# Cross-attention and mixture of experts on one core: ScalarE's row normalisation moved behind its value copies, GpSimd's part of each step rearranged

## The chip, the cores and the metric

One NeuronCore of a Trainium2 chip. The metric is the device time of one execution in microseconds (us), median of several. A NeuronCore has TensorE (matrix products, PE in the profile), VectorE (DVE), ScalarE (ACT), GpSimd (POOL), SyncE (SP, here only for transfers) and 16 DMA engines. Each engine runs its own instructions in order; they meet only at semaphores.

## The reference

x is 32 x 64 x 128 (2048 tokens of width 128), the context has the same shape.

```
a   = layernorm(x)
x   = x + attention(q = a Wq + bq, k = ctx Wk + bk, v = ctx Wv + bv, 16 heads of 8) Wo + bo
n   = layernorm(x)
logits = n @ router_w.T + router_b;  the two best of 8 experts, weights = softmax of their logits
out = n + sum over both experts e of weight * (gelu(n @ w1[e].T + b1[e]) @ w2[e].T + b2[e])
x   = x + layernorm(out) * ln_w + ln_b
```

## The kernel before, in words

The kernel has three stages: the attention with routing, the experts, and the last combination. The change lies in the first, and in what TensorE does between the first and the second.

**The attention stage** takes the 2048 tokens as 16 pairs of sequences (128 rows each, PAIRS). It is a pipeline written out by hand: step v works on pair v in one part, on pair v - 1 in another, and so on to pair v - 6; there are 22 steps (PAIRS + LAST_STAGE). Every engine has its own function `step(v, v0)` with its instructions in the order of the text; `runs(v0, lag)` says whether pair v - lag exists. So the order within an engine's step decides what waits behind what.

- GpSimd (lines 374 to 402): normalises pair v + 1 (`normalise`, lines 338 to 347: x times rstd into xr, a wait for it, plus nmr into xh), adds the output bias to the input of pair v - 2 (`residual`, 349 to 352), takes the second normalisation's variance from VectorE for pair v - 4 and makes veps, nmean, rstd (a power of -0.5) and nmr (387 to 392), in steps 4 to 11 subtracts the half-precision part of one expert's weights (`low_part`, 354 to 361, w_lo), in step 2 fills a blank tile, and scatters the finished rows of some pair (`scatter`, 363 to 372, two indirect DMAs a pair; the table SCATTERS says which pair in which step: one a step, two in steps 11 and 15, the last pair in step 22). Scatters need the slot numbers (pos_ready) and both copies of the row (x2_kept).
- VectorE (459 to 528): weights the attention output (469), statistics and aggregate of pair v - 4's row (476, 482), the two best experts of pair v - 6 (479, 485) and, for the steps in BATCHES, `choose`; then the maximum over the scores of pair v - 1 (491), the low parts of q and k of pair v (495, 497), the four block products qbd (501), the reciprocal (514), the attention's result (518), the logits (525), `place`.
- ScalarE (561 to 595): copies the turned xh (565), doubles the row of pair v - 5 (568, x2_kept), exponential (571), high parts of q and k (`queries_keys`, 548 and 549), the normalised row of pair v - 4 (577, needs nmr of GpSimd), the copy of the values (`values`, 558), the turned columns (585), the half-precision weights (591), the turned maxima nmT (595).
- TensorE (678 to 734): turns xh (691); from step 16 to 20 FILL_TAIL fills (695, products of a zero tile, whose results nobody reads); turned scores of pair v - 2 (`turned_scores`, 639 and 646); projections of pair v (656 to 658); turns the row (702) and the attention output (705); scores of pair v - 1 (`scores`, 624); products with the values (684), around `slots_before` (counts of the chosen experts, 72 to 76); turns the maxima (723, needs nmax, and the value copies, which share its bank); output projection (726) and logits (732). pv_ps after the last of them releases VectorE.
- SyncE loads the context, the experts' weights and writes the blank rows.

**Between the stages** VectorE makes a table of tiles (938 to 969), SyncE reads the first rows of the tiles from it (876) and, when all 32 scatters have landed (rows_out), loads sorted rows of 128 (884). TensorE has GAP_FILL fills in its queue (739), then waits for the table and the rows (1131).

**The experts' stage** has 39 tiles of 128 rows: turn (1131), split (993, 995), three products for each quarter of w1 (1144 to 1146), gelu on ScalarE (1100), eight instructions with w2 (1157), addition (1013), scatter (912). Then comes the combination (1053 to 1109).

Of the kernel before, what the change touches and what calls it, by code (L numbers as in the profile page):

```python
# [12 lines left out]
P = 128  # L13
D = 128
# [17 lines left out]
    ROW_AT.append(ROW_AT[-1] + width)  # L32
ROW_WIDTH = ROW_AT[-1]
WARM = 10
FILL_TAIL = 6

HEADS_COVERED = 4
CHUNK = 4
# [12 lines left out]
            19: (12,), 20: (13,), 21: (14,), 22: (15,)}  # L51
SLOT_AT = 408
TOTAL_AT = SLOT_AT + 3 * EXPERTS
GAP_FILL = 16
SCALE = float(HD) ** -0.5
EPS_IN = 1e-5

# [32 lines left out]
def xattn_moe_kernel(nc, x, ctxT, w4, consts, bo, w_ffn, rows, cols, b1, out):  # L90

    with ExitStack() as stack:
        def sb(name, shape, dt=F32):
            return stack.enter_context(nc.sbuf_tensor(name, shape, dt))
# [49 lines left out]
        nmr = sb("nmr", [P, PAIRS])  # L145
        nmean = sb("nmean", [P, PAIRS])
        xh = [sb(f"xh{i}", [P, D]) for i in range(SLOTS)]
        xr = [sb(f"xr{i}", [P, D]) for i in range(SLOTS)]
        cols_sb = [sb(f"cols_sb{i}", [P, 3, P]) for i in range(SLOTS)]
        r_b = row_sb[:, ROW_AT[2]:ROW_AT[3]]  # L150
        r_w = col_sb[:, P:P + EXPERTS]
# [1 line left out]
        blank = sb("blank", [P, REGION // P, ROW])  # L153
        count8 = row_sb[:, ROW_AT[5]:ROW_AT[5] + EXPERTS]
        before16, ones16 = consts16[:, 0, :], consts16[:, 1, :]
        nmean2 = [sb(f"nmean2_{i}", [P, 1]) for i in range(SLOTS)]
        nmr2 = [sb(f"nmr2_{i}", [P, 1]) for i in range(SLOTS)]
        raw2 = [sb(f"raw2_{i}", [P, 6]) for i in range(SLOTS)]
        mv2 = [sb(f"mv2_{i}", [P, 2]) for i in range(SLOTS)]
# [41 lines left out]
        bvo_sb = sem("bvo_sb")  # L201
        res_ready = sem("res_ready")
        xh_ready = sem("xh_ready")
        xr_ready = sem("xr_ready")

        xT_ps = sem("xT_ps")
        xT_sb = sem("xT_sb")
# [27 lines left out]
        blank_ready = sem("blank_ready")  # L235
        blank_in = sem("blank_in")
        marks_ready = sem("marks_ready")
        nmean2_ready = sem("nmean2_ready")
        top_ready = sem("top_ready")
        top_i_ready = sem("top_i_ready")  # L240
        consts_ready = sem("consts_ready")
# [73 lines left out]
        def _(pool):  # L315
# [21 lines left out]

            def normalise(v, s, reused):
                at = bass.ds(v, 1)
                g.tensor_tensor(xr[s][:], x_sb[:, at, :].rearrange("p a d -> p (a d)"),  # L340
                                rstd[:, at].to_broadcast([P, D]), ALU.mult).then_inc(xr_ready, 1)
                if reused:
                    pool.wait_ge(xT_ps, v - (SLOTS - 1))
                    pool.nop()
                pool.wait_ge(xr_ready, v + 1)
                pool.nop()
                g.tensor_tensor(xh[s][:], xr[s][:], nmr[:, at].to_broadcast([P, D]), ALU.add).then_inc(xh_ready, 1)

            def residual(v):
                at = bass.ds(v, 1)  # L350
# [23 lines left out]
            def step(v, v0, steady=False):  # L374
                if v + 1 < PAIRS:
                    normalise(v + 1, (v + 1) % SLOTS, v + 1 >= SLOTS)
                    if 1 <= v0 < 1 + PAIRS // CHUNK - 1:
                        rstd_of(v0 - 1 + 1)
                if runs(v0, 2, steady):
                    if v0 == 2:  # L380
                        pool.wait_ge(bvo_sb, 1)
                    residual(v - 2)
                if runs(v0, 4, steady):

                    s = (v0 - 4) % SLOTS
                    pool.wait_ge(mv2_ready, v - 3)
                    g.tensor_scalar(veps2[s][:], mv2[s][:, 1:2], EPS_IN, 1.0, ALU.add, ALU.mult).then_inc(veps2_ready, 1)
                    g.tensor_scalar(nmean2[s][:], mv2[s][:, 0:1], -1.0, 1.0, ALU.mult, ALU.mult).then_inc(nmean2_ready, 1)
                    pool.wait_ge(veps2_ready, v - 3)
                    g.tensor_tensor(rstd2[s][:], veps2[s][:], half[:, 0:1], ALU.pow).then_inc(nmean2_ready, 1)  # L390
                    pool.wait_ge(nmean2_ready, 2 * v - 6)
                    g.tensor_tensor(nmr2[s][:], nmean2[s][:], rstd2[s][:], ALU.mult).then_inc(rstd2_ready, 1)  # L392
                if 0 <= v - 4 < EXPERTS:
                    low_part(v - 4)
                if v == 2:
                    g.memset(blank[:, :, 0:D], 0.0).then_inc(blank_ready, 1)
                    g.memset(blank[:, :, D:ROW], NO_ROW).then_inc(blank_ready, 1)
                if v == 6:
                    pool.wait_ge(col_in, 16)
                    g.tensor_copy(xrow[:, :, :, D:ROW].rearrange("p t i o -> p (t i o)"), marks).then_inc(marks_ready, 1)  # L400
                for t in SCATTERS.get(v, ()):
                    scatter(t)
# [9 lines left out]
        def _(dve):  # L412
# [46 lines left out]
            def step(v, v0, steady=False):  # L459
# [28 lines left out]
                if runs(v0, 1, steady):  # L488

                    dve.wait_ge(s_ps, v)  # L490
                    v_.tensor_reduce(nmax[s1][:, :, 0:4], psS.rearrange("p g (i k) -> p g i k", i=4),  # L491
                                     AX.X, ALU.max, negate=True).then_inc(max_ready, 1)
                if runs(v0, 0, steady):
                    dve.wait_ge(hi_ready, v + 1)
                    v_.scalar_tensor_tensor(q_parts[s][:, 1, :], psQ[:, 0:P], bq_s[:, 0:1], q_parts[s][:, 0, :],
                                            ALU.add, ALU.subtract).then_inc(lo_ready, 1)
                    v_.scalar_tensor_tensor(k_parts[s][:, 1, :], psQ[:, P:2 * P], b_col[:, 1:2], k_parts[s][:, 0, :],
                                            ALU.add, ALU.subtract).then_inc(lo_ready, 1)
                    dve.wait_ge(lo_ready, 2 * v + 2)
                    for j in range(4):  # L500
                        last = v_.tensor_scalar(qbd[s][:, :, :, j, :], q_parts[s][:].rearrange("p h (b q) -> p h b q", b=2),  # L501
                                                mh[:, j:j + 1], None, ALU.mult)
                    last.then_inc(bd_ready, 1)
# [31 lines left out]
        def _(act):  # L535
# [25 lines left out]
            def step(v, v0, steady=False):  # L561
# [10 lines left out]
                                 ACT.Exp).then_inc(exp_ready, 1)  # L572
                if runs(v0, 0, steady):
                    queries_keys(v, v0)
                if runs(v0, 4, steady):
                    act.wait_ge(rstd2_ready, v - 3)
                    a.activation(xrow[:, v - 4, 0, 0:D], x1[:, v - 4, :], ACT.Identity, bias=nmr2[s4][:],  # L577
                                 scale=rstd2[s4][:]).then_inc(x2_ready, 1)
                if runs(v0, 0, steady):
                    values(v, v0)  # L580
                if v0 >= 3 and v0 < PAIRS + 5:

# [4 lines left out]
                if 0 <= v - 3 < EXPERTS:  # L587

                    act.wait_ge(wraw_in, 16 * v - 32)
                    at = bass.ds(v - 3, 1)  # L590
                    a.copy(w_hi[:, at, :].rearrange("p a d -> p (a d)"),
                           w_raw[:, at, :].rearrange("p a d -> p (a d)")).then_inc(hi_split, 1)
                if runs(v0, 1, steady):
                    act.wait_ge(mT_ps, v)
                    a.copy(nmT[s1][:], mT).then_inc(mT_sb, 1)
# [6 lines left out]
        def _(pe):  # L602
# [75 lines left out]
            def step(v, v0, steady=False):  # L678
# [10 lines left out]
                if runs(v0, 0, steady):  # L689
                    pe.wait_ge(xh_ready, v + 1)  # L690
                    t_.transpose(psA[:, 0:P], xh[s][:], id32).then_inc(xT_ps, 1)
                if PAIRS <= v < PAIRS + 5:
                    pe.wait_ge(exp_ready, min(v - 2, PAIRS))
                    for _ in range(FILL_TAIL):
                        t_.matmul(psG[:, 0, :], warm[:, 0:P], warm[:], start=True, stop=True)
                if runs(v0, 2, steady):
                    turned_scores(v, v0)
                if runs(v0, 0, steady):
# [6 lines left out]
                    turned = t_.transpose(psA[:, 3 * P:4 * P], att[s3][:].rearrange("p h b c -> p (h b c)"), id32)  # L705
                if v0 >= 3 and v0 < PAIRS + 5:
                    turned.then_inc(attT_ps, 1)
                if runs(v0, 1, steady):
                    scores(v, v0)
                if runs(v0, 2, steady):  # L710
# [499 lines left out]
```

## Time and profile before

| | |
|---|---|
| median of 3 runs | 255.64 us (253.38 to 255.97) |
| the profiled execution | 255.44 us, span in the trace 253.6 us |
| busy share of PE, DVE, ACT, POOL | 74, 64, 48, 53% |
| granted TensorE clock, mean | 0.887 of full |
| attention stage | to about 133 us |
| experts' stage | about 134 to 226 us |
| combination | about 226 to 253.6 us |

### The profile page before, as it was taken

How to read it: one execution, taken by the hardware profiler on the slowest of the kernel's cores; microseconds unless marked ns; L12 is line 12 of the kernel's file. 1: busy time of each engine (PE TensorE's matmuls, PEld its weight loads, DVE VectorE, ACT ScalarE, POOL GpSimd, SP SyncE). 2: the span in 40 equal slices, each digit the busy share in tenths (PEclk: the TensorE clock that was granted, in tenths of full speed). 3: DMA queues.
4: the chain of work that ended last, by engine and by line, in shares of the span. 5: the costliest groups of instructions: out<-in, count | busy, mean ns of one | idle time of the engine just before them, and what ended most of it. 6: DMA issues, size and time to landing. Idle time of an engine off the chain costs nothing.

```text
span 253.6 us, 7372 instructions
## 1 busy us (share of the span) xinstructions
PE 188.5 (74%) x2150; PEld 149.6 (59%) x2155; DVE 162.6 (64%) x690; ACT 122.2 (48%) x401; POOL 134.5 (53%) x238
## 2 busy tenths in 40 slices
PE   6478999998884999786644988898998989860000
PEld 2357877776663777552314977687887968650000
DVE  3389889999895599545494545455555646420993
ACT  2234577676652565331221755455564655520861
POOL 4547576657887776775760144334443544451390
PEclk9657999999998699998985899999999999996555
DMA  5664999772224001110112021112122212105514
GB/s 155 195 219 177 363 345 382 292 263 67 75 74 125 23 21 35 34 33 30 33 55 66 21 65 50 56 50 75 42 64 62 62 48 76 38 31 167 185 51 115
DMA packets 21034, 27.37 MB, mean 108 GB/s; under 512 B 2848, under 2 KB 16416, under 8 KB 19984
## 3 DMA queue, kind: packets, MB, share of 16 engines
q1 hardware_dynamic: 18448, 22.23, 27.1%
q0 software_dynamic: 2272, 4.67, 5.7%
q8 instruction: 14, 0.23, 0.4%
q10 hardware_dynamic: 288, 0.14, 0.4%
q14 instruction: 12, 0.10, 0.2%
HBM read 12.40 MB, written 14.63 MB: 107 GB/s over the span
## 4 chain that ended last, share of the span: by engine, by line
PE 39%; DVE 25%; POOL 14%; issue 8%; DMA 7%; ACT 4%; SPq 2%; POOLq 0%; DVEq 0%; ACTq 0%
PE psM L1157 5%; PE psQ L1157 5%; POOL slot_rows L371 5%; PE psG L1157 5%; PE psG L1144 5%; DVE nmax L491 4%; DVE qbd L501 4%; PE psG L1146 3%; PE psG L1145 3%; DMA xg_row<-slot_rows 3%; DVE att L469 3%; PE psA L1131 2%; POOL rstd L390 2%; DVE x_res L1053 2%; SPq L876 2%
## 5 line engine op out<-in xcount | busy, mean ns | idle before, releaser
L912 POOL DMA_INDIRECT y_rows<-y,dst x39 | 37.3, 957 | 59.9 <-DVE y L1013 58.2
L1100 ACT ACTIVATE h<-psG,b_now 128x128 f32<-128x128 f32 x156 | 44.5, 368 | 43.2 <-PE psG L1146 38.7
L371 POOL DMA_INDIRECT slot_rows<-xrow,pos x32 | 32.2, 1005 | 11.2 <-issue 10.6
L684 PE MATMUL psV<-vbd,pT_all 128*128 128x136 f32 (+3 forms) x256 | 34.9, 289 | 0.8 <-ACT pT_all L571 0.8
L684 PEld LDWEIGHTS psV<-vbd,pT_all 128*128 128x128 f32 x256 | 32.4, 197 | 1.9 <-ACT pT_all L571 1.0
L1144 PE MATMUL psG<-xg_hi,w_hi 128*128 128x128 f16 x156 | 32.2, 229 | 0.2
L1145 PE MATMUL psG<-xg_lo,w_hi 128*128 128x128 f16 x156 | 31.8, 226 | 0.0
L1146 PE MATMUL psG<-xg_hi,w_lo 128*128 128x128 f16 x156 | 31.8, 226 | 0.0
L491 DVE TENSOR_REDUCE nmax<-psG 128x16 f16<-128x1024 f32 x16 | 19.6, 1225 | 5.7 <-PE psG L624 5.1
L571 ACT ACTIVATE pT_all<-psG 128x1024 f32<-128x1024 f32 x16 | 16.4, 1024 | 10.5 <-PE psG L646 10.5
L577 ACT ACTIVATE xrow<-x,nmr,rstd 128x128 f32<-128x128 f32 x16 | 7.9, 493 | 28.0 <-POOL nmr L392 28.0
L501 DVE TENSOR_SCALAR qbd<-q_parts,cst 128x256 f16<-128x256 f16 x64 | 20.6, 408 | 0.6
L1131 PE MATMUL psA<-col_sb,xg_row 128*128 128x128 f32 x39 | 11.6, 299 | 10.6 <-DMA xg_row<-slot_rows 7.1
L1144 PEld LDWEIGHTS psG<-xg_hi,w_hi 128*128 x156 | 15.6, 100 | 4.0 <-issue 1.6
L993 DVE CAST xg_hi<-psA 128x128 f16<-128x128 f32 x39 | 11.1, 284 | 9.2 <-PE psA L1131 9.2
L1145 PEld LDWEIGHTS psG<-xg_lo,w_hi 128*128 x156 | 15.9, 102 | 0.4
L1157 PE MATMUL psM<-w_raw,h 128*128 x104 | 14.9, 286 | 1.5 <-issue 1.5
L1146 PEld LDWEIGHTS psG<-xg_hi,w_lo 128*128 x156 | 15.8, 101 | 0.2
L1157 PE MATMUL psQ<-w_raw,h 128*128 x104 | 14.9, 286 | 1.2 <-issue 1.2
L1157 PE MATMUL psG<-w_raw,h 128*128 x104 | 15.2, 289 | 0.1
L1157 PEld LDWEIGHTS psM<-w_raw,h 128*128 128x128 f32 x104 | 12.6, 191 | 3.3 <-issue 3.2
L469 DVE TENSOR_TENSOR att<-psV,rden 64x64 f32<-64x64 f32 x64 | 14.0, 219 | 0.7
(155 smaller groups left out, 435.4 us busy)
## 6 DMA issues: line engine op xcount, KB each, us to landing
slot_rows<-blank SPq DMA_DIRECT2D x8, 1032.0 KB, 6.1
w_raw<-w_ffn SPq DMA_DIRECT2D x16, 256.0 KB, 3.5
xg_row<-slot_rows SPq DMA_DIRECT2D x39, 64.5 KB, 1.8
w_raw<-y_rows SPq DMA_DIRECT2D x4, 512.0 KB, 5.5
x_sb<-x_rows SPq DMA_DIRECT2D x4, 256.0 KB, 3.3
ctx<-ctxT SPq DMA_DIRECT2D x16, 64.0 KB, 2.9
row_sb<-rows SPq DMA_DIRECT2D x1, 827.5 KB, 5.8
out<-x SPq DMA_DIRECT2D x3, 256.0 KB, 2.3
```

Of the source, the lines that this page charges most:

```text
L371: g.indirect_dma_start(slot_rows, bass.IndirectOffsetOnAxis(pos[:, t, i:i + 1], 0), xrow[:, t, i, :], None).then_inc(rows_out, 16)
L469: last = v_.tensor_tensor(att[s3][64 * b:64 * b + 64, :, h2, :], pv[r, :, b, 8 * h2:8 * h2 + 8], rden[s3][r, :, b:b + 1].to_broadcast([64, ...
L491: v_.tensor_reduce(nmax[s1][:, :, 0:4], psS.rearrange("p g (i k) -> p g i k", i=4), AX.X, ALU.max, negate=True).then_inc(max_ready, 1)
L501: last = v_.tensor_scalar(qbd[s][:, :, :, j, :], q_parts[s][:].rearrange("p h (b q) -> p h b q", b=2), mh[:, j:j + 1], None, ALU.mult)
L684: last = t_.matmul(psV[:, P + 34 * hp:P + 34 * upto].rearrange("p (h b c) -> p b h c", b=2, c=17), pT[s2][:, hp // 2, P * (hp % 2):P * (hp ...
L912: g.indirect_dma_start(y_rows, bass.IndirectOffsetOnAxis(dst[u % GROUP][:], 0), y[u % 3][:], None).then_inc(y_out[u % 3], 16)
L1100: last = a.activation(h[r][:, P * c:P * c + P], psH[r][:, P * c:P * c + P], ACT.Gelu, bias=b1_now[r][:, c:c + 1])
L1131: t_.transpose(psX[:, 0:P], xg[r], id32).then_inc(xg_ps, 1)
L1144: t_.matmul(psH[r][:, f], w1_hi, xg_hi[r][:], start=True, stop=False)
L1145: t_.matmul(psH[r][:, f], w1_hi, xg_lo[r][:], start=False, stop=False)
L1146: last = t_.matmul(psH[r][:, f], w1_lo, xg_hi[r][:], start=False, stop=True)
L1157: last = t_.matmul(psY[r][:, 0:D], h[r][:, f], w2[:, bass.ds(expert, 1), f].rearrange("p a f -> p (a f)"), start=c == 0, stop=c == FC - 1)
```

## The change

- GpSimd's `normalise` is one tensor_scalar (multiply, add) into xh; xr and its semaphore go.
- The residuals follow a table, RESIDUALS: pairs 0 and 1 in step 2, 2 and 3 in step 3, and so on to 14 and 15 in step 9.
- nmean leaves GpSimd; nmr is made by VectorE behind the maximum, in one scalar_tensor_tensor, with a wait for rstd. GpSimd's second normalisation is veps and rstd.
- `low_part` waits for the scores of its own step (s_ps).
- ScalarE's row (577) comes behind the value copy, the turned columns and the half-precision weights, ahead of the turned maxima, and waits for VectorE's nmr.
- FILL_TAIL is 3 for 6; these fills stand behind the transposes, write psQ, and wait for lo_ready. GAP_FILL is 36 for 16.

```diff
-FILL_TAIL = 6
+FILL_TAIL = 3
-GAP_FILL = 16
+GAP_FILL = 36
+
+RESIDUALS = {2: (0, 1)} | {v: (2 * v - 4, 2 * v - 3) for v in range(3, 10)}
...
             def normalise(v, s, reused):
                 at = bass.ds(v, 1)
-                g.tensor_tensor(xr[s][:], x_sb[:, at, :].rearrange("p a d -> p (a d)"),
-                                rstd[:, at].to_broadcast([P, D]), ALU.mult).then_inc(xr_ready, 1)
                 if reused:
                     pool.wait_ge(xT_ps, v - (SLOTS - 1))
-                    pool.nop()
-                pool.wait_ge(xr_ready, v + 1)
-                pool.nop()
-                g.tensor_tensor(xh[s][:], xr[s][:], nmr[:, at].to_broadcast([P, D]), ALU.add).then_inc(xh_ready, 1)
+                g.tensor_scalar(xh[s][:], x_sb[:, at, :].rearrange("p a d -> p (a d)"), rstd[:, at], nmr[:, at],
+                                ALU.mult, ALU.add).then_inc(xh_ready, 1)
...
-                if runs(v0, 2, steady):
-                    if v0 == 2:
-                        pool.wait_ge(bvo_sb, 1)
-                    residual(v - 2)
+                if v0 == 2:
+                    pool.wait_ge(bvo_sb, 1)
+
+                for t in RESIDUALS.get(v, ()):
+                    residual(t)
...
-                    g.tensor_scalar(nmean2[s][:], mv2[s][:, 0:1], -1.0, 1.0, ALU.mult, ALU.mult).then_inc(nmean2_ready, 1)
                     pool.wait_ge(veps2_ready, v - 3)
-                    g.tensor_tensor(rstd2[s][:], veps2[s][:], half[:, 0:1], ALU.pow).then_inc(nmean2_ready, 1)
-                    pool.wait_ge(nmean2_ready, 2 * v - 6)
-                    g.tensor_tensor(nmr2[s][:], nmean2[s][:], rstd2[s][:], ALU.mult).then_inc(rstd2_ready, 1)
+                    g.tensor_tensor(rstd2[s][:], veps2[s][:], half[:, 0:1], ALU.pow).then_inc(rstd2_ready, 1)
                 if 0 <= v - 4 < EXPERTS:
+
+                    pool.wait_ge(s_ps, v)
                     low_part(v - 4)
...
                     v_.tensor_reduce(nmax[s1][:, :, 0:4], psS.rearrange("p g (i k) -> p g i k", i=4),
                                      AX.X, ALU.max, negate=True).then_inc(max_ready, 1)
+                if runs(v0, 4, steady):
+                    dve.wait_ge(rstd2_ready, v - 3)
+                    v_.scalar_tensor_tensor(nmr2[s4][:], mv2[s4][:, 0:1], -1.0, rstd2[s4][:], ALU.mult, ALU.mult
+                                            ).then_inc(nmr2_ready, 1)
...
                 if runs(v0, 0, steady):
                     queries_keys(v, v0)
-                if runs(v0, 4, steady):
-                    act.wait_ge(rstd2_ready, v - 3)
-                    a.activation(xrow[:, v - 4, 0, 0:D], x1[:, v - 4, :], ACT.Identity, bias=nmr2[s4][:],
-                                 scale=rstd2[s4][:]).then_inc(x2_ready, 1)
-                if runs(v0, 0, steady):
                     values(v, v0)
...
                     a.copy(w_hi[:, at, :].rearrange("p a d -> p (a d)"),
                            w_raw[:, at, :].rearrange("p a d -> p (a d)")).then_inc(hi_split, 1)
+                if runs(v0, 4, steady):
+                    act.wait_ge(nmr2_ready, v - 3)
+                    a.activation(xrow[:, v - 4, 0, 0:D], x1[:, v - 4, :], ACT.Identity, bias=nmr2[s4][:],
+                                 scale=rstd2[s4][:]).then_inc(x2_ready, 1)
...
-                if PAIRS <= v < PAIRS + 5:
-                    pe.wait_ge(exp_ready, min(v - 2, PAIRS))
-                    for _ in range(FILL_TAIL):
-                        t_.matmul(psG[:, 0, :], warm[:, 0:P], warm[:], start=True, stop=True)
                 if runs(v0, 2, steady):
                     turned_scores(v, v0)
...
                 if v0 >= 3 and v0 < PAIRS + 5:
                     turned.then_inc(attT_ps, 1)
+                if PAIRS <= v < PAIRS + 5:
+
+                    pe.wait_ge(lo_ready, 2 * PAIRS)
+                    for _ in range(FILL_TAIL):
+                        t_.matmul(psQ[:], warm[:, 0:P], warm[:], start=True, stop=True)
                 if runs(v0, 1, steady):
                     scores(v, v0)
```

## Rows read from the trace of the kernel before

**Rows 1.** The waits: engine, line, releaser: us in total, times, longest.

```profile
ACT xrow L577 <- POOL nmr L392: 28.0, 15, 4.8
POOL veps L387 <- DVE mv L482: 15.3, 11, 2.5
```

**Rows 2.** Stretches: length, then PE, PEld, DVE, ACT, POOL busy (instructions), granted clock, DMA.

```profile
58.23:63.95 5.72, 4.98 (x79) 4.06 (x80) 5.20 (x21) 3.94 (x11) 4.92 (x9) 1.00 0.27 80
63.95:70.36 6.41, 5.35 (x82) 4.26 (x83) 5.78 (x22) 3.96 (x12) 5.52 (x11) 1.00 0.30 74
70.36:76.89 6.53, 5.15 (x80) 4.24 (x81) 5.79 (x22) 3.56 (x11) 5.51 (x10) 1.00 0.27 73
76.89:87.44 10.55, 7.01 (x82) 5.47 (x82) 5.29 (x22) 3.79 (x11) 7.96 (x18) 0.68 0.28 81
87.44:92.60 5.16, 5.11 (x82) 4.34 (x83) 4.95 (x21) 3.39 (x10) 3.70 (x8) 1.00 0.09 29
98.23:104.59 6.36, 5.08 (x77) 3.44 (x77) 5.14 (x24) 2.76 (x7) 4.82 (x7) 1.00 0.10 31
```

**Rows 3.** Groups by line: busy us, mean ns of one, idle ahead of it.

```profile
L684 PE MATMUL psV<-vbd,pT_all 128*128 128x136 f32 (+3 forms) x256 | 34.9, 289 | 0.8 <-ACT pT_all L571 0.8
...
L371 POOL DMA_INDIRECT slot_rows<-xrow,pos x32 | 32.2, 1005 | 11.2 <-issue 10.6 <-DVE pos L87 0.3 <-ACT xrow L568 0.3
...
L359 POOL TENSOR_TENSOR w_lo<-w_raw,w_hi 128x512 f16<-128x512 f32 x8 | 9.3, 1165 | 0.0
L390 POOL TENSOR_TENSOR rstd<-veps,half 128x1 f32<-128x1 f32 x16 | 9.0, 564 | 0.0
...
L351 POOL TENSOR_TENSOR x_res<-x_sb,bvo 128x128 f32<-128x128 f32 x16 | 7.3, 457 | 0.2
...
L340 POOL TENSOR_TENSOR xr<-x_sb,rstd 128x128 f32<-128x128 f32 x16 | 6.6, 412 | 0.3
L347 POOL TENSOR_TENSOR xh<-xr,nmr 128x128 f32<-128x128 f32 x16 | 6.4, 398 | 2.5 <-PE psA L691 0.5
...
L388 POOL TENSOR_SCALAR nmean<-mv 128x1 f32<-128x1 f32 x16 | 3.0, 191 | 1.3
L392 POOL TENSOR_TENSOR nmr<-nmean,rstd 128x1 f32<-128x1 f32 x16 | 3.0, 189 | 1.3
...
L964 DVE SCALAR_TENSOR_TENSOR codes<-e_min 128x38 f32<-128x38 f32 x1 | 0.2, 199 | 0.0
```

**Rows 4.** Timeline in step 12: start, us, instruction, idle time before it and releaser.

```profile
81.24 0.49 ACT L577 ACTIVATE xrow<-x,nmr,rstd 128x128 f32<-128x128 f32 x1 [4.48 <-POOL nmr L392]
...
82.30 0.27 PE L723 MATMUL psM<-id,nmax 128*128 128x128 f16 x1 [3.50 <-ACT vbd L558]
```

**Rows 5.** Timeline at the end of the attention stage.

```profile
116.93 0.49 ACT L577 ACTIVATE xrow<-x,nmr,rstd 128x128 f32<-128x128 f32 x1 [4.78 <-POOL nmr L392]
...
121.64 1.08 POOL L371 DMA_INDIRECT slot_rows<-xrow,pos  x1 [0.53 <-issue]
...
130.60 0.97 POOL L371 DMA_INDIRECT slot_rows<-xrow,pos  x1 [0.31 <-issue]
```

**Rows 6.** The chain that ended last, at the first sorted rows.

```profile
133.77 1.88 DMA xg_row<-slot_rows
```

**Rows 7.** Stretches between the stages and of the first tiles, columns as before.

```profile
129.60:135.60 6.00, 0.00 (x0) 0.00 (x0) 4.28 (x12) 0.19 (x1) 1.79 (x3) 0.67 0.19 53
135.60:141.50 5.90, 5.01 (x41) 4.58 (x41) 3.36 (x14) 2.44 (x10) 0.00 (x0) 0.50 0.22 52
```

**Rows 8.** Timeline of VectorE: the block products in steps 11 and 15.

```profile
72.14 1.77 DVE L501 TENSOR_SCALAR qbd<-q_parts,cst 128x256 f16<-128x256 f16 x4
...
100.01 0.88 DVE L501 TENSOR_SCALAR qbd<-q_parts,cst 128x256 f16<-128x256 f16 x4
```

**Rows 9.** Timeline of TensorE: fills at the lower clock and at the full one.

```profile
118.41 2.72 PE L695 MATMUL psG<-warm 128*128 128x512 bf16 x6
...
125.89 3.61 PE L739 MATMUL psG<-warm 128*128 128x512 bf16 x15
```

More of the change, by code:

```diff
@@ L147, in xattn_moe_kernel @@
         xh = [sb(f"xh{i}", [P, D]) for i in range(SLOTS)]
-        xr = [sb(f"xr{i}", [P, D]) for i in range(SLOTS)]
         cols_sb = [sb(f"cols_sb{i}", [P, 3, P]) for i in range(SLOTS)]
@@ L155, in xattn_moe_kernel @@
         before16, ones16 = consts16[:, 0, :], consts16[:, 1, :]
-        nmean2 = [sb(f"nmean2_{i}", [P, 1]) for i in range(SLOTS)]
         nmr2 = [sb(f"nmr2_{i}", [P, 1]) for i in range(SLOTS)]
@@ L203, in xattn_moe_kernel @@
         xh_ready = sem("xh_ready")
-        xr_ready = sem("xr_ready")
         xT_ps = sem("xT_ps")
@@ L237, in xattn_moe_kernel @@
         marks_ready = sem("marks_ready")
-        nmean2_ready = sem("nmean2_ready")
+        nmr2_ready = sem("nmr2_ready")
         top_ready = sem("top_ready")
```

## The prediction

> **What bounds the kernel now.** I read the waits first, then a table of stretches cut at each start of VectorE's row maximum (line 491, once per step; step v starts with maximum v), then the single rows of the odd steps. The largest wait in the attention stage is ScalarE's: 28.0 us over 15 steps in front of the normalised row (line 577), always for GpSimd's `nmr` [rows 1]. The stretches say when that matters. Steps 9 to 12 take 5.72, 6.41, 6.53 and 10.55 us, of which VectorE is busy 5.20, 5.78, 5.79 and 5.29; step 13 takes 5.16 with 4.95 busy [rows 2]. So an undisturbed step belongs to VectorE, with some 0.2 us of waits, and steps 10 to 12 belong to something else. GpSimd's own list gives it [rows 3]: per step veps and nmean 0.19 each, rstd 0.56, nmr 0.19, w_lo 1.17, xr 0.41, xh 0.40, x_res 0.46, and two scatters of 1.01 with 0.35 ahead of each: 2.7. With the gaps between, that is about 6.4, the 6.41 and 6.53 of steps 10 and 11. Step 11 has four scatters, and GpSimd is late by some 3.5 us: ScalarE sits 4.48 us ahead of line 577, its copies of the values stand behind it, and TensorE's transpose of the maxima waits 3.50 us for them [rows 4]. TensorE's granted clock falls to a mean of 0.68 in that step [rows 2].
>
> At the end of the stage GpSimd is full: from 121.64 (scatter 12) to 130.60 eight scatters stand back to back, and the first read of the sorted rows starts at 133.77, 3.17 us after the last [rows 5, 6]. TensorE has run out of fills by then: 0.00 busy and a mean clock of 0.67 from 129.6 to 135.6, then 0.50 while the first tiles run [rows 7]. From there to the end nothing is touched.
>
> **The change, part by part**, against the profiled execution: 255.44 us with a span of 253.6; the median shown, 255.64, is 0.2 more.
>
> *xh in one operation.* Off: 0.41 + 0.40 and a gap of about 0.15 per step. On: one tensor_scalar of 128x128. The trace has that form only at 128x1 (0.19); a two-input operation of 128x128 takes 0.40 [rows 3]. Between 0.19 and 0.81 (twice the two-input one, then nothing is won); I take 0.45, nearest to the row of the same size. The very first of these stands ahead of the first transpose: -0.45 at the head.
>
> *nmean and nmr leave GpSimd* (0.19 each), and VectorE gains one operation with a wait, behind its maximum. The nearest is a 128x38 one of the same form, 0.199 [rows 3]; the bounds are 0 (it fills a gap of VectorE's) and 0.4 (its 0.2 and as much of a wait). I take 0.15. VectorE being the bound, it is on the path: steps 4 to 8, +0.75. Behind the waiting operation stand the low parts of q and k and the block products, and TensorE's next scores wait for these. From the aggregate GpSimd needs veps and rstd, 0.9 with gaps; the maximum takes 1.2, so the wait is free unless GpSimd is late.
>
> *Residuals by step 9.* The same sixteen, two a step in steps 2 to 9. GpSimd waits 15.3 us for VectorE's aggregate in 11 steps [rows 1], 1.4 each, which covers 0.46; uncovered it would be 0.46 a step. From step 10 on 0.46 a step is gone. They run beside VectorE's block products, where before xr, xh and one residual ran, so I count no further collision there; both ends are 0 and +0.46 in six steps.
>
> *Gated w_lo.* In steps 10 and 11 w_lo, late, ran beside the block products: 1.77 us for the four, against 0.88 where GpSimd was scattering [rows 8]. Gated by the step's scores and, more to the point, with GpSimd on time, it runs beside the maximum. VectorE's steps 9, 10, 11: busy 5.20, 5.78, 5.79, less 0.2, 0.8, 0.8, plus 0.15, plus 0.2 waits: 5.35 each. That is 16.05 for 18.66: -2.6.
>
> A row that could speak against the change: from step 10 on it is the scatters that lie beside the products. Over all 32 they average 1.005 [rows 3], and the 0.88 of step 15 was beside scatters [rows 8], so I add nothing. The Trainium skill (SBUF — State Buffer, Who interferes with whom) says that a tensor_scalar of VectorE in a two-port mode and GpSimd exclude each other for a whole instruction, and that a DMA issued by GpSimd starves meanwhile. By that rule each scatter pair beside the products would grow by up to their 0.88; it is a rival below.
>
> *Step 12.* GpSimd after the change: step 10 is 0.9 + 1.2 + 2.7 + 0.45 = 5.2, on time; step 11 with two pairs 7.8, late by 2.4. VectorE reaches its new wait 1.3 after the aggregate and finds rstd 2.4 + 0.9 after: with what step 10 left over a stall of 1.8. The step: 5.29 - 0.3 (products clear of GpSimd) + 0.15 + 0.2 + 1.8 = 7.1 for 10.55: -3.45. Queued behind the stall are the products and, on ScalarE, the copy of the turned maxima; the values are not, which is what the reorder buys.
>
> *Steps 13 to 15.* 13 and 14: +0.15 each. Step 15, 6.36 with VectorE 5.14 busy, has six fills (each 0.21 at full clock [rows 9]) ahead of the turned scores of step 16; now three stand behind the transposes, beside the exponential. It falls to VectorE's 5.14 + 0.15 + 0.2 = 5.5: -0.85. With the head -0.45 and +0.75, the last maximum comes 6.3 earlier, near 98.3.
>
> *Steps 16 to 21.* The bound is the path to scatter 12, 17.05 us after the last maximum. Step 17's turned scores lose 1.3 of fills, 0.65 of it returns ahead of the values' products: -0.6. Steps 18 and 19 have rstd and then a scatter on GpSimd, each without nmean and nmr: -0.4 and -0.4. ScalarE's copy of the turned columns stood behind a wait of 4.78 us in step 18 [rows 5]; it goes early, but GpSimd's eight scatters, 8.96 us from first to last, set the end, so I count nothing for it. Together -1.4; up to the first rows, 7.7.
>
> *GAP_FILL 36.* TensorE's last small product to the first rows' arrival was 9.8 us (fills from 125.89 [rows 9], rows landed at 133.77 + 1.88 [rows 6]), and comes to about 10.4, as the table shortens by some 0.6 more than the scatters. 36 fills take 7.8 at full clock and up to 16 at the lower (six in 2.72) [rows 9]. With nine or ten at the lower clock, likely after a tail in which the fills are halved, they end at about 10. Then the first three tiles run at full clock: their stretch of 5.9 at 0.50, 5.01 of it busy [rows 7], halves but for VectorE's conversions: -1.8. If all are fast, TensorE idles 2.6 us; the clock was falling in the stall of step 12, in which the transpose waited 3.50 us [rows 2, 4], and the gain may be 0. I take -1.8.
>
> Sum: -0.45 + 0.75 - 2.6 - 3.45 + 0.3 - 0.85 - 1.4 - 1.8 = -9.5: 255.44 becomes **245.9 us**.
>
> **The rivals.**
> *The clock falls before the first tile* (28%): all as above without -1.8, 247.7. For it: full-speed fills end 2.6 us early. Against: the tail is thin.
> *VectorE pays more* (12%): the new operation costs 0.4 and not 0.15 in steps 4 to 15 (+3.0) and each second residual holds a product (+2.7, six steps): 251.6. For it: VectorE has hardly a gap in steps 4 to 9. Against: those collisions are there already.
> *The scatters are held* (4%), so that taking work off GpSimd doesn't do what it should. If the four products hold GpSimd's descriptors up, each step with both costs GpSimd 0.88: steps 10 and 11 lengthen the stall of step 12 by 1.8, step 15 (four scatters) makes one of 0.9 in step 16: 248.6. For it: products and GpSimd's w_lo do stretch each other, 1.77 for 0.88 [rows 8]. Against: the scatters' mean of 1.005. The rule named above is this one.
> *Slower: TensorE stays at the lower clock from step 16 through the fills* (7%). Place: half as many fills per tail step, in a tail that is thinner. Price: the sixteen value products of steps 16 and 17 (0.136 each [rows 3]) double, +4.4; fills on the path +1.3; 36 fills take 15.7 and hold the first tile 5.3: 256.9, more if the first tiles follow slowly. It decides from where the last fills outlast the 10.4 us, 24 at the lower clock; it ends above 255.6 only if the tail is slow too. For it: 0.50 to 0.68 in rows. Against: VectorE's and GpSimd's gains leave the tail denser.
>
> **Numbers.** Forecast 49%, the rivals 28, 12, 4 and 7. Low end 243.0: no stall in step 12 (-1.8) and a nearly free operation on VectorE (-0.1 in twelve steps). High end 251.5, the dear VectorE. Above 1%, about what a measurement of this kernel tells from no change: faster 0.87, same 0.08 (rivals 2 and 5 in part), slower 0.05.
>
> **What would show it.** Right: ScalarE's wait in front of the row shrinks from 28 us and no step waits on value copies; maxima 5.3 to 5.5 apart from step 9, near 7 in step 12 with VectorE idle for rstd; the last near 98; eight scatters back to back from about 114; clock 1.0 in the first tiles. Wrong: steps 4 to 8 longer by over 0.3 each; step 12 above 8; a first tile behind fills; GpSimd waiting between the last scatters, which would mean that the logits' chain, not GpSimd, ends the stage.

## The result, and the profile after

The changed kernel takes 247.53 us (median of 6 runs, 244.6 to 249.03) where the kernel before took 255.81 beside it (6 runs): a ratio of 0.9629, 95% interval 0.956 to 0.9698. On another chip it was 247.71 against 256.6, 0.9693 (0.963 to 0.9755). The forecast was 245.9, with a range of 243.0 to 251.5. The ratios here and below are of the fast executions alone, those within 1.5% of the fastest of their kernel; three of the six executions of the changed kernel (248.58 to 249.03) are above that, among them the one of the first profile.

The times of the changed kernel lie 4.4 us apart, and part of that could be traced. The first profile is of the longest of the six, 249.03 us with a span of 246.9; a second profile of the same kernel (experiment 1) is of an execution at 247.44 with a span of 245.4. Both are used below.

The waits of the changed kernel, first profile (us in total, times, longest):

```profile
POOL veps L383 <- DVE mv L477: 26.2, 13, 3.7
ACT xrow L589 <- DVE nmr L490: 20.9, 16, 2.6
...
DVE nmr L490 <- POOL rstd L385: 3.2, 4, 1.4
```

ScalarE still waits 20.9 us in front of its row, for 28.0 before [rows 1], but the copies of the values no longer stand behind it, only the short copy of the turned maxima. GpSimd waits 26.2 us for VectorE, for 15.3: it has become the engine with time to spare. Stretches between the starts of two maxima (length, busy of PE, PEld, DVE, ACT, POOL, granted clock, DMA), steps 9 to 13 and 15, for [rows 2]:

```profile
58.73:64.47 5.74, 5.30 (x83) 4.41 (x84) 5.53 (x23) 3.89 (x13) 4.86 (x8) 1.00 0.25 77
64.47:69.74 5.27, 4.56 (x80) 3.64 (x79) 5.11 (x24) 3.75 (x12) 3.98 (x6) 1.00 0.34 90
69.74:75.51 5.77, 5.28 (x83) 4.38 (x84) 5.57 (x22) 3.37 (x11) 4.79 (x6) 1.00 0.31 85
75.51:82.34 6.83, 4.80 (x80) 3.73 (x78) 5.07 (x24) 3.51 (x11) 4.87 (x9) 0.91 0.39 116
82.34:90.66 8.32, 8.32 (x79) 7.08 (x79) 5.33 (x22) 3.04 (x9) 4.58 (x7) 0.50 0.06 19
...
96.37:101.91 5.54, 4.33 (x75) 3.16 (x75) 5.12 (x25) 2.66 (x7) 4.38 (x5) 1.00 0.11 36
```

Steps 10 and 12 have come down to VectorE's own time plus the forecast stall, 5.27 for 6.41 and 6.83 for 10.55. Step 13 has not: TensorE is busy for all of its 8.32 us, at a granted clock of 0.50, that is, 1.2 GHz. The same stretches of the second profile, steps 12 and 13:

```profile
76.08:82.69 6.61, 4.57 (x80) 3.65 (x79) 5.07 (x23) 3.42 (x11) 4.76 (x8) 1.00 0.40 121
82.69:87.77 5.08, 5.00 (x81) 4.27 (x82) 4.88 (x22) 3.15 (x10) 3.67 (x7) 1.00 0.11 31
```

The program is the same; step 13 is 3.24 us shorter, and TensorE is busy 5.00 us in it at a clock of 1.00 for 8.32 at 0.50. What comes right ahead of it is alike in both: TensorE idle for the turned maxima, behind VectorE's wait for rstd. Further back the two executions differ: in step 2 the granted clock was 0.92 in the first profile and 0.86 in the second. Timeline of step 12, first profile, for [rows 4]:

```profile
78.12 0.16 DVE L490 SCALAR_TENSOR_TENSOR nmr<-mv,rstd 128x1 f32<-128x1 f32 x1 [1.38 <-POOL rstd L385]
...
78.32 0.49 ACT L589 ACTIVATE xrow<-x,nmr,rstd 128x128 f32<-128x128 f32 x1 [2.60 <-DVE nmr L490]
...
79.02 0.29 PE L637 MATMUL psG<-nmT,spread 32*128 32x128 f16 x8 [1.29 <-ACT nmT L593]
```

The end of the stage, for [rows 5], first scatter of pair 12 and the last of all, in the same timeline:

```profile
116.09 1.03 POOL L366 DMA_INDIRECT slot_rows<-xrow,pos  x1 [0.20 <-issue]
...
125.01 0.95 POOL L366 DMA_INDIRECT slot_rows<-xrow,pos  x1 [0.30 <-issue]
```

Still eight back to back, 8.92 us apart. Between the stages (timeline of TensorE, for [rows 9]) and in the stretches of the last fills and the first tiles, for [rows 7]:

```profile
120.41 10.40 PE L738 MATMUL psG<-warm 128*128 128x512 bf16 x36
```

```profile
128.60:130.64 2.04, 2.04 (x11) 0.88 (x9) 0.07 (x1) 0.00 (x0) 0.00 (x0) 1.00 0.31 64
130.64:135.53 4.89, 4.06 (x41) 2.76 (x41) 3.33 (x14) 2.32 (x10) 0.00 (x0) 1.00 0.24 54
```

36 fills take 10.40 us, since the first of them ran at the lower clock, and end at 130.81; the first transpose, modelled to overlap the last of them, starts at 130.64. The first three tiles run at 1.00 for 0.50 before.

Where the time went, by marks that all three profiles have (us):

| | before | after, first | after, second |
|---|---|---|---|
| start to the last maximum | 104.59 | 101.91 | 98.79 |
| last maximum to the first scatter of pair 12 | 17.05 | 14.18 | 14.18 |
| to the last scatter | 8.96 | 8.92 | 8.93 |
| to the first transpose of a tile | 5.09 | 5.63 | 5.46 |
| to the first product with w2 | 5.78 | 4.89 | 5.39 |
| to the end of the span | 112.1 | 111.4 | 112.65 |
| span | 253.6 | 246.9 | 245.4 |

### The profile page after: what moved, and what is told of

It reads as the page before. It is cut to its first block, busy times and chain, and to the rows that moved or that the text cites. A ratio compares the mean times of both kernels' runs of the same rounds, so it can differ in the third digit from the quotient of the medians.

```text
span 246.9 us, 7350 instructions
## 1 busy us (share of the span) xinstructions
PE 189.4 (77%) x2159; PEld 148.9 (60%) x2160; DVE 164.2 (66%) x706; ACT 122.2 (49%) x401; POOL 123.5 (50%) x190
## 4 chain that ended last, share of the span: by engine, by line
PE 48%; DVE 32%; DMA 7%; issue 6%; POOL 4%; ACT 1%; SPq 1%; DVEq 0%; POOLq 0%; ACTq 0%
PE psQ L1156 6%; PE psG L1156 6%; DVE nmax L486 5%; PE psM L1156 5%; PE psG L1143 5%; DVE qbd L500 5%; DVE att L464 5%; PE psG L738 4%; PE psV L682 4%; PE psG L1145 3%; PE psG L1144 3%; DMA ctx<-ctxT 3%; POOL slot_rows L366 2%; PE psA L1130 2%; DVE x_res L1052 2%
## 5 line engine op out<-in xcount | busy, mean ns | idle before, releaser
L682 PE MATMUL psV<-vbd,pT_all 128*128 128x136 f32 (+3 forms) x256 | 35.9, 294 | 0.0
L682 PEld LDWEIGHTS psV<-vbd,pT_all 128*128 128x128 f32 x256 | 33.7, 203 | 1.0
L1143 PE MATMUL psG<-xg_hi,w_hi 128*128 128x128 f16 x156 | 30.9, 222 | 0.2 <-issue 0.2
L1145 PE MATMUL psG<-xg_hi,w_lo 128*128 128x128 f16 x156 | 30.5, 219 | 0.0
L1144 PE MATMUL psG<-xg_lo,w_hi 128*128 128x128 f16 x156 | 30.5, 219 | 0.0
L500 DVE TENSOR_SCALAR qbd<-q_parts,cst 128x256 f16<-128x256 f16 x64 | 17.9, 374 | 0.6
L589 ACT ACTIVATE xrow<-x,nmr,rstd 128x128 f32<-128x128 f32 x16 | 7.9, 494 | 20.9 <-DVE nmr L490 20.9
L1143 PEld LDWEIGHTS psG<-xg_hi,w_hi 128*128 x156 | 15.1, 97 | 4.5 <-issue 1.9
L383 POOL TENSOR_SCALAR veps<-mv 128x1 f32<-128x1 f32 x16 | 3.0, 191 | 26.4 <-DVE mv L477 26.2
L1144 PEld LDWEIGHTS psG<-xg_lo,w_hi 128*128 x156 | 15.3, 98 | 0.3
L1145 PEld LDWEIGHTS psG<-xg_hi,w_lo 128*128 x156 | 15.1, 97 | 0.2
```

Of the source, the lines that this page charges most:

```text
L682: last = t_.matmul(psV[:, P + 34 * hp:P + 34 * upto].rearrange("p (h b c) -> p b h c", b=2, c=17), pT[s2][:, hp // 2, P * (hp % 2):P * (hp ...
L1143: t_.matmul(psH[r][:, f], w1_hi, xg_hi[r][:], start=True, stop=False)
L1144: t_.matmul(psH[r][:, f], w1_hi, xg_lo[r][:], start=False, stop=False)
L1145: last = t_.matmul(psH[r][:, f], w1_lo, xg_hi[r][:], start=False, stop=True)
```

## The experiments

The theory after the result had three parts: GpSimd's load was the larger part of the loss before; the lower clock in step 13 comes from the idle time in step 12; VectorE's new operation costs more than forecast. Ratios are to the kernel before on the same chip, with their 95% interval.

**1. The changed kernel again.**

> The changed kernel as it is, beside the others of this call. Theory (the stall of step 12 takes the clock with it): the maximum of step 13 to that of step 14 takes about 8.3 us with a granted clock well under 1.00, as in the first profile of the changed kernel, and the time is 245 to 249. Rival (the 8.3 us were a chance of one execution): step 13 takes 5.3 to 5.6 us at clock 1.00 and step 12 still about 6.8.

247.71 us, 0.9693 (0.963 to 0.9755). Step 13 took 5.08 us at clock 1.00, step 12 6.61. So the rival was right for this execution: nothing in the program forces the 8.3 us. It is a matter of the clock's state, which differs between executions of one program.

**2. Fills in the stall.**

```diff
                     t_.transpose(psA[:, 0:P], xh[s][:], id32).then_inc(xT_ps, 1)
+                if v == 13:
+                    for _ in range(7):
+                        t_.matmul(psG[:, 0, :], warm[:, 0:P], warm[:], start=True, stop=True)
```

> Seven fills in front of the turned scores of step 13, where TensorE waited 1.29 us for the turned maxima. Theory (idleness in the stall lets the clock fall, and the lower clock is what step 13 pays): clock 1.00 in steps 12 and 13, step 13 at 5.4 us, the time 2 to 3 us under that of the changed kernel. Rival (the length of step 13 has another cause, as VectorE's or GpSimd's lateness): step 13 stays near 8, and the fills themselves add 0 to 0.5 us.

246.09 us, 0.9614 (0.9556 to 0.9671), by the medians 1.6 less than the changed kernel beside it; the intervals overlap. Steps 12 and 13 took 6.61 and 5.08 at 1.00, as in experiment 1 without fills, so the profile alone proves nothing; the fills cost no time in these steps either. In this profile the clock fell later, to a mean of 0.83 in step 15, which took 6.41 us for 5.54. The rival, a step 13 near 8 us at the full clock, appears in neither profile. One thing came that the prediction had as a sign of being wrong: the 36 fills between the stages took 10.85 us, and the first transpose of a tile started 2.40 us after the first read of rows, for 1.76 in experiment 1; the fills held it.

**3. The pairs spread.**

```diff
-SCATTERS = {..., 11: (2, 3), 12: (4,), 13: (5,), ...}
+SCATTERS = {..., 11: (2,), 12: (3,), 13: (4, 5), ...}
```

> One pair is scattered in steps 11 and 12 and two in step 13, where GpSimd has no low weights to make, in place of two in step 11. Theory (GpSimd's load in step 11, 7.8 us for a step of 5.4, makes the stall): VectorE's wait for rstd in step 12 (1.38 us) goes, step 12 takes 5.4 us, and the wait after two pairs without low weights, in step 14, is under 0.5; with the stall the fall of the clock goes too: 3 to 4.5 us less than the changed kernel. Rival (only the stall goes, the clock falls anyhow): 1.4 less. Rival 2 (the end of the stage is set by the eight scatters at its end, whatever comes before): no gain.

247.31 us, 0.9672 (0.9615 to 0.973): no gain over the changed kernel that can be measured. Step 12 fell to 5.27 as expected, without its stall: the two pairs in step 11 did make it. But two pairs without low weights beside them still made GpSimd late, and the stall moved (stretches of steps 12 to 15):

```profile
75.36:80.63 5.27, 4.49 (x80) 3.64 (x79) 5.11 (x23) 3.49 (x11) 2.85 (x5) 1.00 0.46 127
80.63:85.70 5.07, 4.98 (x81) 4.26 (x82) 4.86 (x22) 3.14 (x10) 3.88 (x6) 1.00 0.10 31
85.70:92.38 6.68, 5.15 (x81) 4.08 (x80) 5.41 (x26) 3.80 (x12) 4.48 (x8) 0.93 0.13 42
92.38:98.92 6.54, 5.83 (x77) 4.61 (x77) 5.24 (x26) 2.35 (x5) 4.98 (x7) 0.81 0.13 40
```

Step 14 has a wait of VectorE for rstd of 1.04 us, where I had expected under 0.5, and the clock fell behind it: 0.93, then 0.81. The last maximum comes at 98.92, against 98.79. The gain in step 12 was paid back in 14 and 15.

**4. GAP_FILL back at 16.**

```diff
-GAP_FILL = 36
+GAP_FILL = 16
```

> GAP_FILL back at 16, all else as changed. Theory (36 fills keep the clock up for the first tiles): granted clock 0.50 in the first three tiles, which take 5.8 us from first transpose to the first product with w2 in place of 4.9; 0.9 to 1.8 us slower than the changed kernel. Rival (the fills end as the rows arrive and hold the first tile as much as they save): within 0.3 us.

248.68 us, 0.9694 (0.9624 to 0.9765). The median is 1.0 more than in experiment 1, and the ratios can't be told apart. The profile shows the mechanism (first three tiles, same columns):

```profile
130.96:136.54 5.58, 4.78 (x40) 4.37 (x41) 3.21 (x14) 2.21 (x9) 0.00 (x0) 0.52 0.26 56
```

At 0.52 the tiles take 5.58 us, with 36 fills 4.89 at 1.00 and, in experiment 1, where the fills ended 0.85 us ahead of the rows, 5.39 at 0.76. So the 20 fills are worth 0.2 to 0.7 us there.

**5. ScalarE's order alone**, on the kernel before: the block of line 577 moved behind line 592, the last of the half-precision weights.

> The kernel before with ScalarE's row moved behind the value copy, the turned columns and the half-precision weights; GpSimd and the fills as before. Theory (GpSimd's list of 6.4 us sets steps 10 and 11 and its lateness step 12): the transpose of the maxima no longer waits for the value copies, step 12 falls from 10.55 to 8 or 9, steps 10 and 11 stay near 6.4, and step 18 loses its 1.9 us of copy behind the row; 2 to 3 us faster than before. Rival (the values' place was the whole cause): 6 us or more faster.

250.16 us against 255.4, 0.9788 (0.973 to 0.9845). That is 5.2 us by the medians, more than the 2 to 3 expected, and short of the rival's 6. Steps 10 and 11 took 5.86 and 6.24, step 12 9.94: GpSimd's late row still holds the turned maxima, and TensorE also waits 1.6 us there for xh. The 8 to 9 us expected for step 12 did not come. The profile is of the slowest of the four executions (252.71), whose step 3 took 6.20 us at a granted clock of 0.72, for 4.65 at 1.00 before; so it doesn't show where all of the 5.2 us lie.

**6. GpSimd's three edits alone**, on the kernel before.

> The kernel before with xh in one operation, residuals in steps 2 to 9 and gated low weights; nmean and nmr still on GpSimd, ScalarE's order and the fills as before. Theory (GpSimd's load is the larger part): steps 10 and 11 come down to 5.4 to 5.7, step 12 to 8 or less, and the scatters at the end start earlier by 4 to 6 us: 4 to 6 us faster than before. Rival (VectorE is the bound anyway): 1 us or less.

251.16 us, 0.9873 (0.98 to 0.9947): 3.2 us by the ratio, 4.2 by the medians. Steps 10 and 11 came out as expected, 5.54 and 5.72; step 12, expected at 8 or less, took 8.71, and the first scatter of pair 12 came at 117.36 for 121.64. The single operation for xh takes 477 ns in the mean. By the ratios GpSimd's part (3.2) is not larger than ScalarE's order (5.4), so the first part of the theory is not borne out. The three edits were not run one by one: VectorE's busy time in step 10 fell too, from 5.78 to 5.10 us, so how much is GpSimd's shorter list and how much w_lo's move away from the products stays open.

**7. nmean and nmr back on GpSimd**, in the changed kernel.

```diff
+                    g.tensor_scalar(nmean2[s][:], mv2[s][:, 0:1], -1.0, 1.0, ALU.mult, ALU.mult).then_inc(nmean2_ready, 1)
...
+                    g.tensor_tensor(nmr2[s][:], nmean2[s][:], rstd2[s][:], ALU.mult).then_inc(nmr2_ready, 1)
...
-                    dve.wait_ge(rstd2_ready, v - 3)
-                    v_.scalar_tensor_tensor(nmr2[s4][:], mv2[s4][:, 0:1], -1.0, rstd2[s4][:], ALU.mult, ALU.mult
-                                            ).then_inc(nmr2_ready, 1)
```

> The changed kernel with nmean and nmr back on GpSimd; ScalarE's row waits for these, VectorE has neither the operation nor the wait. Theory (the operation lies on the path of VectorE's steps at 0.1 to 0.15 each, and its wait costs 1.4 us in step 12): steps 5 to 8 shorter by 0.1 each; step 12 without VectorE's wait, but with the turned maxima later by 0.3; in all between 1 us faster and 1 us slower than the changed kernel, since GpSimd's last scatters start some 0.4 later in each of steps 18 and 19. Rival (moving nmr was a main part of the gain): 2 us or more slower.

248.96 us, 0.975 (0.9674 to 0.9825), 1.2 to 1.4 more than the changed kernel by the medians, just outside what I had expected and short of the rival. Steps 5, 6, 7 and 9 are shorter by 0.4, 0.3, 0.3 and 0.4, so the operation on VectorE did cost more than 0.15; but step 12 takes 8.22 us (clock 0.82) for 6.61, and the first scatter of pair 12 comes 15.68 after the last maximum, for 14.18.

**8. The old fills in steps 16 to 20**: six, ahead of the turned scores, GAP_FILL 36.

> The changed kernel with the fills of steps 16 to 20 as before: six, ahead of the turned scores; GAP_FILL 36. Theory (six fills of 0.21 stand on the path in steps 16 and 17, and in the others in a gap): step 15 longer by 0.8, step 17's value products later by another 0.6: 1 to 2 us slower, less what a higher clock in steps 18 to 20 gives back. Rival (VectorE or GpSimd sets these steps): within 0.3 us.

247.0 us, 0.9685 (0.9632 to 0.9739): like the changed kernel, as the rival has it. Step 15 was 5.64 for 5.54; the scatters of pair 12 came 14.94 after the last maximum, 0.76 later than in both profiles of the changed kernel. The 0.85 forecast for step 15 was not the fills' doing: ScalarE's order alone, with the old fills, had brought that step from 6.36 to 5.82 (experiment 5). Nor is the 0.76 surely theirs: experiments 2 and 9, with the changed tail, have 14.84 and 15.18 there, behind a step 15 at a clock of 0.83 and 0.88.

**9. nmr with one tensor input.** VectorE's new operation in one of the steps with low weights (timeline of step 6, first profile):

```profile
41.97 1.16 POOL L354 TENSOR_TENSOR w_lo<-w_raw,w_hi 128x512 f16<-128x512 f32 x1
...
42.38 0.76 DVE L490 SCALAR_TENSOR_TENSOR nmr<-mv,rstd 128x1 f32<-128x1 f32 x1
```

An operation on one number a partition takes 0.76 us and ends within 10 ns of GpSimd's w_lo. Where GpSimd scatters it takes 0.15. Of the eight steps with low weights it takes 0.76 to 0.79 in six, 0.29 in step 8 and 0.33 in step 10. Steps 5, 6 and 7 grew by 0.5, 0.3 and 0.3 against the kernel before; steps 4 and 8 did not.

```diff
-                    v_.scalar_tensor_tensor(nmr2[s4][:], mv2[s4][:, 0:1], -1.0, rstd2[s4][:], ALU.mult, ALU.mult
+                    v_.tensor_scalar(nmr2[s4][:], mv2[s4][:, 0:1], rstd2[s4][:, 0:1], -1.0, ALU.mult, ALU.mult
```

> The changed kernel with VectorE's nmr as a tensor_scalar: the mean is its one tensor input, rstd a column operand. In the changed kernel this operation takes 0.76 us where GpSimd makes low weights and 0.15 where it scatters. Theory (with two inputs in SBUF it is held until GpSimd's w_lo ends): 0.1 to 0.2 us in all 16, steps 5 to 8 shorter by 0.3 to 0.4 each unless the block products stretch in its place, and 1 to 2.5 us in all. Rival (it is a tensor_scalar now and is held like the block products): still 0.7, no gain. Rival 2 (VectorE isn't what sets these steps): 0.15 each, no gain in time.

246.25 us against 255.39, 0.9624 (0.9576 to 0.9671). Group of the operation, count and mean ns, in this run:

```profile
L490 DVE TENSOR_SCALAR nmr<-mv,rstd 128x1 f32<-128x1 f32 x16 | 3.3, 207 | 4.3 <-POOL rstd L385 4.3
```

and in the second profile of the changed kernel:

```profile
L490 DVE SCALAR_TENSOR_TENSOR nmr<-mv,rstd 128x1 f32<-128x1 f32 x16 | 6.5, 406 | 3.7 <-POOL rstd L385 3.7
```

0.20 in all sixteen; steps 5, 6, 7, 9 and 11 are 5.22, 5.53, 5.66, 5.15 and 5.18 for 5.58, 6.00, 6.01, 5.73 and 5.78. The four products give a little back, 1.38 to 1.44 us for 1.18 in steps 4, 5 and 7. Steps 4 to 11 together are 2.9 us shorter. A gain in time is not shown: the medians of the changed kernel are 1.3 and 1.5 us higher, but were not taken beside this one, and the ratio is 0.9629 and 0.9693 for the changed kernel against 0.9624 here. In the execution that was profiled the clock fell in steps 12 and 13 (0.87 and 0.50), and the last maximum came at 100.76 all the same. The Trainium skill (SBUF — State Buffer, Who interferes with whom) says that a VectorE instruction with two SBUF inputs contends with a GpSimd instruction that reads SBUF, and that one with a single input, outside the two-port modes, does not. The runs agree: 0.76 with two, 0.20 with one tensor input and a column operand, beside the same w_lo.

**10. The low weights behind nmr.**

```diff
-                    pool.wait_ge(s_ps, v)
+                    pool.wait_ge(nmr2_ready, v - 3)
```

> The changed kernel with the low weights gated by VectorE's nmr and not by the scores. Theory (whatever VectorE operation of the contending kinds lies beside w_lo is stretched): nmr 0.15 in all steps; the block products, beside w_lo now, go from about 1.2 to 1.7 us in steps 4 to 11, and these steps are as long as in the changed kernel or 0.2 longer each. Rival (the 0.76 comes from the wait for rstd or from the semaphore): nmr still 0.7 or more, products as before.

246.96 us, 0.9693 (0.9626 to 0.9761), as the changed kernel. nmr takes 152 ns in the mean, and the block products pay:

```profile
L500 DVE TENSOR_SCALAR qbd<-q_parts,cst 128x256 f16<-128x256 f16 x64 | 21.1, 415 | 0.6
...
L490 DVE SCALAR_TENSOR_TENSOR nmr<-mv,rstd 128x1 f32<-128x1 f32 x16 | 2.4, 152 | 4.3 <-POOL rstd L385 4.3
```

374 ns a product in the changed kernel, 415 here; four take 1.70 in steps 4, 5, 7 and 8 for 1.18. The wait isn't what made nmr long: it is the neighbour.

**11. Order and GpSimd's edits together**, on the kernel before, nmr on GpSimd, fills as before.

> The kernel before with both parts: ScalarE's order and GpSimd's three edits; nmr on GpSimd, the fills as before. The order alone gave a ratio of 0.979, GpSimd alone 0.987. Theory (each takes off a part of the same lateness and they add up, the fills being worth about 1 us and the move of nmr little): 0.965 to 0.975, steps 10 and 11 near 5.5, step 12 near 8. Rival (the two overlap, either alone gives most): 0.975 to 0.98.

248.24 us, 0.9766 (0.9711 to 0.9821). Alone they were 0.979 and 0.987; together the sum would be 0.966. The two seem to overlap, as the rival has it, though the 0.010 between is no more than the three intervals allow. A likely reason, not tested: once ScalarE's values no longer stand behind the row, much of GpSimd's lateness is hidden anyway.

**12. The column operand and the fills in the stall.**

> The changed kernel with the column operand and seven fills ahead of step 13's turned scores. Theory (both losses are separate): steps 5 to 8 as in the run with the column operand, steps 12 to 14 at clock 1.00 in each execution, 1.5 to 3.5 us faster than the changed kernel, the fastest kernel here. Rival (what is won in steps 4 to 9 is lost where GpSimd is late in step 12): 0 to 1 us.

244.14 us (241.91 to 245.69) against 255.39, 0.9552 (0.9502 to 0.9601), the fastest kernel here, 2.1 us by the medians under experiment 9 beside it (1.8 by the ratios, whose intervals overlap). Steps 11 to 13:

```profile
67.93:73.11 5.18, 5.15 (x82) 4.37 (x83) 4.97 (x23) 3.43 (x10) 4.31 (x6) 1.00 0.34 103
73.11:80.31 7.20, 6.24 (x86) 4.37 (x86) 5.06 (x23) 3.57 (x11) 5.22 (x9) 1.00 0.45 119
80.31:85.47 5.16, 5.14 (x82) 4.35 (x83) 4.95 (x23) 3.25 (x10) 3.60 (x7) 1.00 0.10 30
```

Step 12 is longer (7.20), since VectorE gets to it earlier and GpSimd doesn't: that part of the gain is given back. The clock stays at 1.00 through both steps. The fills of a stall gave 1.6 us on one chip and 2.1 on the other, with one profile of each.

Six profiles are of kernels that have VectorE's nmr in step 12, the pairs as in the changed kernel and no fills in the stall: both of the changed kernel, experiments 4, 8, 9 and 10. Three of them (the first, experiments 4 and 9) show step 13 at 0.50 and 8.3 us. In a fourth, experiment 10, the clock fell within step 12 and was back in step 13; in the second profile and in experiment 8 it stayed at 1.00. Step 13 of experiment 4, then steps 12 and 13 of experiment 10:

```profile
83.04:91.37 8.33, 8.33 (x79) 7.09 (x79) 5.35 (x22) 3.04 (x9) 4.60 (x7) 0.50 0.06 19
```

```profile
75.82:83.52 7.70, 5.73 (x80) 4.50 (x78) 5.07 (x23) 2.95 (x9) 5.64 (x10) 0.81 0.39 114
83.52:88.61 5.09, 4.93 (x79) 4.25 (x80) 4.88 (x22) 3.42 (x10) 3.39 (x6) 0.96 0.10 31
```

Neither of the two with fills shows a fall there. That is in line with the theory; it would take more profiles to show it. A rival is left: the state that the clock brings along from earlier. In step 2 it was 0.92, 1.00 and 1.00 in the three with step 13 at 0.50, 0.86 and 0.83 in the two without a fall, and 0.76 and 0.75 in the two with fills; so the fills were not seen in an execution that had begun like those three. For the fills speaks experiment 10, which began at 0.74, almost as these two, and fell behind a wait of VectorE of 2.21 us, for 1.99 in experiment 12.

## Why the prediction was right, and where it was off

By its own terms, in us (measured in the second profile, the one without the fall of the clock):

| step | forecast | measured |
|---|---|---|
| head, one xh | -0.45 | -0.3 (the first maximum at 14.0; 13.5 in the first profile) |
| steps up to 8, VectorE's operation | +0.75 | +1.4 (+1.1 of it in steps 4 to 8) |
| steps 9, 10, 11 | -2.6 | -1.9 |
| step 12 | -3.45 | -3.9 (first profile -3.7) |
| steps 13, 14 | +0.3 | -0.2 (first profile +3.2) |
| step 15 | -0.85 | -0.8 |
| last maximum to scatter 12 | -1.4 | -2.9 |
| fills ahead of the first tiles | -1.8 | -0.4 (first profile -0.9) |

The total came nearer than its terms, and that is in part luck. VectorE's operation and steps 9 to 11 cost 1.4 us more than forecast and the first tiles gained 1.4 less, while steps 12 to 14 and the tail gave 2.5 more.

*What bounds the kernel.* Right in the main. With GpSimd's three edits alone steps 10 and 11 fell to 5.5 and 5.7 (experiment 6); but ScalarE's order alone also took them to 5.9 and 6.2 (experiment 5), so GpSimd's list of 6.4 us was not all that set them. The stall of step 12 was forecast at 1.8 us and was 1.38; experiment 3 shows that the two pairs of step 11 make it.

*xh in one operation.* 0.45 was taken, 0.458 measured in the first profile.

*VectorE's operation.* The mechanism (it is on the path) was right, its size wrong: the term was 0.15 a step, from a row of the same form that ran alone, and it is 0.76 to 0.79 in six of the eight steps with low weights. The reason lies one step before: the prediction put w_lo beside the maximum and counted that as free. VectorE's new operation stands right behind the maximum, w_lo ends 0.7 us after it, and the two contend. Experiments 9 and 10 show it from both sides. It also explains steps 9 to 11, forecast at 16.05 us together: 16.79 in the second profile, 15.43 with the column operand (experiment 9).

*Residuals by step 9.* No further collision was counted. The other 0.3 of the steps up to 8 lies in steps 1 to 3, which have no such operation: in step 3 the four products took 1.16 us for 0.88, with four residuals on GpSimd for two.

*The rival of dear scatters* fell: scatters average 997 ns. *The dear VectorE* was in part true, by the contention far more than by the residuals. *Slower* did not come: the clock was 0.50 in the last 4 us ahead of scatter 12 and in the first fills (first profile), and scatter 12 came 14.18 after the last maximum all the same. *The clock before the first tile*: 1.00 over the first three tiles in the first profile and 0.76 in the second, where the fills ended 0.85 us early.

*The clock.* The forecast had the fall of the clock only between the stages and, in the rival of a slower tail, from step 16. Where it did happen was step 13, in some executions: 3.2 us that belonged to no term, though [rows 2] had the same in step 12 before. It does not account for the 1.6 us by which the median of 247.53 lies above the forecast: the execution of the second profile, without that fall, took 247.44. There it is the first tiles (1.4), VectorE's operation with steps 9 to 11 (1.4), and stretches that the forecast left as they were, 0.4 from the last scatter to the first transpose and 0.5 from the first product with w2 to the end, less the 2.5 named above.

*Steps 16 to 21.* Underrated. I had counted nothing for the wait ahead of a scatter, which is 0.20 behind rstd where it was 0.53 behind nmr [rows 5], nor for ScalarE's early copy of the columns. For nmean and nmr I had 0.8; experiment 7, which gives them back to GpSimd, comes 1.50 later. The fills' part may be the 0.76 of experiment 8; the copy's was not measured by itself. Right: the eight scatters kept their 8.9 us.

*Fills between the stages.* 10.4 us in the first profile, near the forecast for a lower clock at their start; the tiles gained 0.9 and not 1.8, as their pace at full clock is VectorE's two conversions, one transpose behind the other. After the last scatter 0.4 to 0.5 us more pass to the first tile than before, which I haven't settled; in other runs the same stretch goes from 4.51 us (experiment 7, 36 fills) to 5.62 (experiment 6, 16 fills), so the number of fills doesn't explain it.

## What to carry to other kernels

An instruction put on a busy engine is priced by its neighbours, not by its own row alone: look at what GpSimd does at that moment before you give VectorE a second tensor input, and try a column operand in its place. Relief for an engine that is late and relief for those who wait behind it can overlap; measure them together before adding them up. A stall in a stage of matrix products costs itself and, in some executions, the clock after it; fills in the stall cost little here, and the spread of a kernel's times can be a sign of it. When a total comes out right, compare the terms all the same.

## What the runs showed of the hardware that was not expected

- A VectorE operation on 128x1 with two SBUF inputs took 0.76 us beside GpSimd's 128x512 subtraction, 0.15 without it, and 0.20 beside it with one tensor input and a column operand.
- The same program, with the same stall of 1.3 us of TensorE in step 12 (1.29 and 1.30), ran step 13 at a granted clock of 0.50 in one execution (8.32 us) and at 1.00 in another (5.08 us).
- A GpSimd scatter started 0.53 us after the 128x1 product of nmr (kernel before), and 0.20 us after the power that makes rstd (changed kernel).
